# Start-up of a four-layer low-rank-adapter kernel: index table ahead of x, adapter factors two units earlier, projection one row earlier

## Chip, cores and metric

The kernel runs on the 8 cores of one Trainium2 chip, one batch element per core, with no exchange between cores. The metric is the device time of the slowest core, in microseconds (us). Five engines of a core matter here: TensorE (PE, with its weight loads PEld), VectorE (DVE), ScalarE (ACT), GpSimd (POOL), and SyncE (SP), which issues the plain DMAs. POOL issues the indirect DMAs ("gathers"), which fetch rows that an index in SBUF picks.

## What is computed

Per batch element, x is 256 tokens by 1024 features. Four layers are added to it in turn, each with low-rank factors that an integer per batch element selects:

```
x = x + (x @ W.T + b + 2 * (x @ A0[id0]) @ B0[id0])                    # layer 0
g = x @ Wg.T + 0.5 * lora(x, Ag[id1], Bg[id1]);  u = the same with Wu   # layer 1, 2752 wide
x = x + (h @ Wd.T + 0.5 * lora(h, Ad[id1], Bd[id1]))  with h = silu(g) * u
x = x + (x @ B2[id2].T) @ A2[id2].T                                    # layer 2
x = x + (x @ B3[id3].T) @ A3[id3].T                                    # layer 3
```

Only layer 0's beginning is touched by the change.

## The kernel before

Everything is kept transposed: features on the 128 partitions, tokens along the free dimension. Weights come as 75 "units" of 128 x 1024 numbers, two units (1 MB) per DMA, into three `raw` slots. To get fp32 accuracy each unit, and x too, is split in two fp32r parts: ACT rounds it (`whi`, "hi"), DVE subtracts to get the rest (`wlo`, "lo"). PE multiplies hi with both halves of x at once (128x512) and lo with the high half (128x256): 16 matmuls for a unit of layer 0, a "row" below (`m` in the code; a row is one 128-feature tile of the output, and row m uses unit m).

The order of work on each engine is the order in which its block of code issues it. An engine waits only at semaphores (`wait_ge`), and what stands behind a waiting instruction on the same engine waits too.

The beginning goes as follows. SP issues x, the index table `ids_rule`, then the weight DMAs. POOL writes two constant tiles for PE's warm-up, zeroes eight tiles, and then waits for `rows_known`, that is, for DVE to have worked out in `find_rows()` which rows to gather; then it issues the gather of `a0` (128 rows of 512 B) and of `b0` (64 rows of 4 KB). PE runs warm-up matmuls on the constant tiles, whose results nobody reads, and then row 0 as soon as the first half of unit 0 is split. The first units are split in parts, `W_PARTS` in order: unit 0 in two halves, then units 1, 2 and 3 whole. `a0_hi`/`a0_lo` and `b0_hi`/`b0_lo` are the same split for the gathered factors.

PE computes `t0`, the projection of x on A0 (8 matmuls of 128x512, called proj below), behind row `FIRST_ADD - 1`. ACT and DVE turn `t0` into the adapter's rows `r0` (`round_rows` on ACT, `sum_rows` and `rows_of` on DVE). With `r0` and `b_first` PE closes each row by one matmul more, `add_b0`; rows that ran before `r0` was there are closed together behind row `FIRST_ADD`. Only a closed row can be read: DVE's `x1(m)` adds it to x.

Three pieces of layer 0's code set the order that the change touches: the loops `first_hi`/`first_lo` with `if n == A0_AT`, which put `a0` behind part n of `W_PARTS`; the lines behind them with `b0`, `unit_hi(RING)` (unit 4) and `round_rows`; and PE's loop over m. PE needs row 6's accumulator bank back from row 2, so it waits there for `x1_done`.

Of the kernel before, what the change touches and what calls it, by code (L numbers as in the profile page):

```python
# [16 lines left out]
TB, H, F, RANK = 256, 1024, 2752, 16  # L17
# [20 lines left out]
RING = 4  # L38
# [54 lines left out]
FOLD_AT = 9  # L93
FOLD_A_AT = 15
N_ZEROED = 8
FIRST_ADD = 3
WARM_UP = 72
WARM_BASE, WARM_STEP = 99, 365
WIDE = range(KH - 1)
HIDDEN_LAG = 2  # L100
AGU_AT = 2
A0_AT = 3


def bgu_part(f):
# [4 lines left out]
def adapted_layers(nc, x, bias_mask, ids_rule, weights, last_weights, a0, b0, agu, bgu, ad, ua2, v, bd, ur, s23,  # L110
                   out):
    with ExitStack() as ctx:  # L112
# [144 lines left out]

        @block.sync
        def _(sp):
            sp.dma_start(res[:], x).then_inc(x_in, 16)  # L260
            sp.dma_start(ids_rule_sb[:], ids_rule).then_inc(ids_in, 16)  # L261
            for q in range(N_LOADS):
                s = q % RAWS
                if q == 1:
                    sp.dma_start(bias_mask_sb[:], bias_mask).then_inc(bias_mask_in, 16)
                if q >= RAWS:
                    sp.wait_ge(split_done, split_count(2 * (q - RAWS) + 1))
                if 2 * q + 1 < N_UNITS:
                    sp.dma_start(raw[:, s, :], weights[q]).then_inc(raw_in[s], 16)
                else:  # L270
                    sp.dma_start(raw[:, s, 0:UNIT], last_weights).then_inc(raw_in[s], 16)
            for n, (a, b) in enumerate(OUT_PARTS):
                sp.wait_ge(x4_done, n + 1)
                sp.dma_start(out[:, a:b, :], res[:, a:b, :]).then_inc(out_done, 16)
            sp.wait_ge(out_done, 16 * len(OUT_PARTS))
# [51 lines left out]
        def _(act):  # L327
# [11 lines left out]
            def b0_hi():  # L339
                act.wait_ge(zeroed, N_ZEROED)  # L340
                act.wait_ge(gathered[G_B0], 16)
                rounded(b_first[0:GRP], b_raw[0:GRP]).then_inc(factor_hi, 1)
# [71 lines left out]
            def round_rows(t, n, rows=slice(0, P)):  # L414
                act.wait_ge(t_full, n)
                if n > T_0:
                    act.wait_ge(rows_ready, n - 1)
                if n < T_UV:
                    nc.scalar.activation(rows_sum[rows], t[rows, TB:2 * TB], ACT.Copy).then_inc(t_low, 1)
                    act.wait_ge(t_whole, n)  # L420
                    t = rows_sum
                rounded(rows_hi[rows], t[rows]).then_inc(t_rounded, 1)
# [52 lines left out]
            for n in range(len(W_PARTS)):  # L475
                first_hi(n)
                if n == A0_AT:
                    a0_hi()
            b0_hi()
            unit_hi(RING)  # L480
            round_rows(t0, T_0)
            unit_hi(RING + 1)
            for m in range(KH):
                if m < KH - 2:
# [35 lines left out]
        def _(dve):  # L520
# [155 lines left out]
            def find_rows():  # L676
# [10 lines left out]
                dve.wait_ge(scaled_ids, 2)  # L687
                nc.vector.tensor_tensor(bgu_rows[:], bgu_rows[:], bgu_rule[:, 1, :], ALU.add).then_inc(rows_known, 1)

            for n in range(len(X_PARTS)):  # L690
                first_x_lo(n)
                if n == 0:
                    find_rows()
            for n in range(len(W_PARTS)):
                first_lo(n)
                if n == A0_AT:
                    a0_lo()
            dve.wait_ge(bias_mask_in, 16)
            dve.wait_ge(zeroed, N_ZEROED)
            b0_lo()  # L700
            unit_lo(RING)
            sum_rows(t0, T_0)
            dve.wait_ge(t_rounded, T_0)
            rows_of(r0, rows_sum).then_inc(rows_ready, 1)
            unit_lo(RING + 1)
            for m in range(KH):
                x1(m)
# [49 lines left out]
        def _(pe):  # L757
# [32 lines left out]
            def add_b0(m):  # L790
                mm(x1_bank[m][:, 0:TB], b_first[:, tile(m)], r0[:], stop=True).then_inc(group_done, 1)

            pe.wait_ge(warm_made, 2)
            for _ in range(WARM_UP):
                mm(tgu[:, 0:TB], warm_w[:], warm_x[:], True, True)
            for m in range(KH):
                if m >= KH - 2:
                    pe.wait_ge(x1_done, m - 3)
                if m >= RING:
                    unit_ready(m)  # L800
                for k in range(KH):
                    if m < RING:
                        pe.wait_ge(split_done, sum((u, a) <= (m, k) for u, a, _ in W_PARTS))
                    if m == 0:
                        pe.wait_ge(x_split, part_of(X_PARTS, k) + 1)
                    if m in WIDE:
                        wide(x1_bank[m][:], m, k, x_both[:, k], k == 0)
                    else:
                        thrice(x1_bank[m][:, 0:TB], m, k, xhi[:, k, :], xlo[:, k, :], k == 0)
                if m == FIRST_ADD - 1:  # L810
                    pe.wait_ge(factor_done, F_A0)
                    pe.wait_ge(zeroed, N_ZEROED)
                    for k in range(KH):
                        ins = project(t0, a_first[:, k, :], x_both[:, k], k == 0, k == KH - 1)
                    ins.then_inc(t_full, 1)
                if m == FIRST_ADD:
                    pe.wait_ge(factor_done, F_B0)
                    pe.wait_ge(rows_ready, T_0)
                    for late in range(FIRST_ADD):
                        add_b0(late)  # L820
                if m >= FIRST_ADD:
                    add_b0(m)
# [212 lines left out]
```

## Time and profile before

| | us |
|---|---|
| three timed runs: median (lowest to highest) | 245.65 (245.22 to 246.02) |
| the profiled execution, its own time | 246.19 |
| its span on the slowest core (core 5), first to last instruction | 244.4 |
| its spans on the other cores | 242.2 to 243.7 |
| PE busy on core 5 | 235.2 (96% of the span) |
| DVE, ACT, POOL busy on core 5 | 161.1, 128.1, 18.6 |

The span runs from a core's first instruction to its last; the metric adds 246.19 - 244.4 = 1.79 us around it. Times inside a core count from the start of its own span. A busy PE is not PE at full speed: its clock can be granted at half (1.2 GHz) or at full (2.4 GHz), which the profile shows as 0.50 and 1.00.

### The profile page before, as it was taken

How to read it: one execution, taken by the hardware profiler on the slowest of the kernel's cores; microseconds unless marked ns; L12 is line 12 of the kernel's file. 1: busy time of each engine (PE TensorE's matmuls, PEld its weight loads, DVE VectorE, ACT ScalarE, POOL GpSimd, SP SyncE). 2: the span in 40 equal slices, each digit the busy share in tenths (PEclk: the TensorE clock that was granted, in tenths of full speed). 3: DMA queues.
4: the chain of work that ended last, by engine and by line, in shares of the span. 5: the costliest groups of instructions: out<-in, count | busy, mean ns of one | idle time of the engine just before them, and what ended most of it. 6: DMA issues, size and time to landing. Idle time of an engine off the chain costs nothing.

```text
span 244.4 us, 3571 instructions; the slowest of 8 cores (242.2 to 244.4 us)
## 1 busy us (share of the span) xinstructions
PE 235.2 (96%) x1406; PEld 209.3 (86%) x1406; DVE 161.1 (66%) x249; ACT 128.1 (52%) x209; POOL 18.6 (8%) x32
## 2 busy tenths in 40 slices
PE   7979999999999999999999999999999999999981
PEld 7968889888888888888888888888988888888971
DVE  0454799779866687657888665966946565566224
ACT  2355466368755567545777546755744443433010
POOL 6201011004410100000200000000000000000000
PEclk9979999999999999999999999999999999999996
DMA  6998377706997385444597443455554446500004
GB/s 161 263 300 247 145 239 251 283 0 214 270 298 292 118 302 177 174 172 130 178 262 272 177 150 134 181 186 182 177 212 174 172 172 192 206 36 0 3 0 172
DMA packets 7552, 44.43 MB, mean 182 GB/s; under 512 B 1184, under 2 KB 1440, under 8 KB 2800
## 3 DMA queue, kind: packets, MB, share of 16 engines
q1 hardware_dynamic: 6480, 40.39, 48.9%
q0 software_dynamic: 1056, 3.82, 5.8%
q8 instruction: 11, 0.18, 0.3%
q14 instruction: 5, 0.04, 0.1%
HBM read 43.16 MB, written 1.05 MB: 181 GB/s over the span
## 4 chain that ended last, share of the span: by engine, by line
PE 92%; DMA 4%; DVE 1%; ACT 0%; SPq 0%; DVEq 0%; issue 0%
PE acc L759 84%; PE proj L759 7%; DMA raw<-in_weights 4%; DVE res L752 1%; DVE wlo L522 0%; ACT whi L329 0%; DVEq L112 0%; DVE r_uv L614 0%; SPq L261 0%; ACT rows_hi L329 0%; SPq L260 0%
## 5 line engine op out<-in xcount | busy, mean ns | idle before, releaser
L759 PE MATMUL acc<-x_both,whi 128*128 128x512 f32 (+1 forms) x408 | 140.8, 388 | 1.8 <-DVE wlo L522 1.8
L759 PE MATMUL acc<-x_both,wlo 128*128 128x256 f32 x392 | 110.5, 282 | 0.0
L522 DVE TENSOR_TENSOR wlo<-raw,whi 128x1024 fp32r<-128x1024 f32 (+1 forms) x73 | 88.1, 1208 | 26.4 <-ACT whi L329 26.4
L759 PEld LDWEIGHTS acc<-x_both,whi 128*128 128x128 f32 x408 | 76.1, 189 | 16.3 <-DVE wlo L522 2.0
L329 ACT ACTIVATE whi<-raw 128x1024 fp32r<-128x1024 f32 (+1 forms) x73 | 75.6, 1040 | 18.0 <-PE acc L759 14.1
L759 PEld LDWEIGHTS acc<-x_both,wlo 128*128 128x128 f32 x392 | 74.9, 191 | 1.3
L759 PE MATMUL acc<-act_both,whi 128*128 128x512 f32 (+1 forms) x189 | 59.6, 370 | 0.0
L759 PE MATMUL acc<-act_both,wlo 128*128 128x256 f32 x168 | 47.0, 280 | 0.0
L759 PEld LDWEIGHTS acc<-act_both,whi 128*128 128x128 f32 x189 | 34.1, 188 | 5.8
L759 PEld LDWEIGHTS acc<-act_both,wlo 128*128 128x128 f32 x168 | 31.7, 189 | 0.1
L329 ACT ACTIVATE x_both<-res 128x256 fp32r<-128x256 f32 (+2 forms) x19 | 8.8, 473 | 37.0 <-DVE res L637 16.7
L443 ACT ACTIVATE hidden<-acc 128x256 f32<-128x256 f32 x21 | 8.1, 384 | 22.3 <-PE acc L759 22.2
L648 DVE TENSOR_TENSOR hidden<-acc,hidden 128x256 f32<-128x256 f32 x21 | 8.9, 423 | 15.2 <-ACT hidden L443 15.2
L522 DVE TENSOR_TENSOR x_both<-res,x_both 128x256 fp32r<-128x256 f32 (+2 forms) x19 | 9.3, 493 | 12.9 <-ACT x_both L329 12.9
L436 ACT ACTIVATE gate_act<-acc 128x256 f32<-128x256 f32 x21 | 8.0, 379 | 13.7 <-PE acc L759 13.5
L648 DVE TENSOR_TENSOR gate_act<-acc,gate_act 128x256 f32<-128x256 f32 x21 | 8.9, 422 | 5.5 <-ACT gate_act L436 5.3
L759 PE MATMUL proj<-warm_x,warm_w 128*128 128x256 f32 x72 | 10.4, 314 | 1.4 <-POOL warm_x L294 1.4
L759 PEld LDWEIGHTS proj<-warm_x,warm_w 128*128 128x128 f32 x72 | 10.2, 223 | 1.4 <-POOL warm_x L294 1.4
L655 DVE TENSOR_TENSOR hidden<-gate_act,hidden 128x256 f32<-128x256 f32 x21 | 8.9, 426 | 2.6 <-DVE hidden L648 0.5
L329 ACT ACTIVATE act_both<-hidden 128x256 fp32r<-128x256 f32 x21 | 8.8, 418 | 3.1 <-DVE hidden L655 1.8
L450 ACT ACTIVATE gate_act<-gate_act 128x256 f32<-128x256 f32 x21 | 8.6, 409 | 2.2 <-DVE gate_act L648 2.1
L522 DVE TENSOR_TENSOR act_both<-hidden,act_both 128x256 fp32r<-128x256 f32 x21 | 8.8, 418 | 0.0
(115 smaller groups left out, 151.6 us busy)
## 6 DMA issues: line engine op xcount, KB each, us to landing
raw<-in_weights SPq DMA_DIRECT2D x36, 1024.0 KB, 5.1
res<-in_x SPq DMA_DIRECT2D x1, 1024.0 KB, 7.5
out_y<-res SPq DMA_DIRECT2D x3, 256.0 KB, 2.7
raw<-in_last_weights SPq DMA_DIRECT2D x1, 512.0 KB, 3.2
out_y<-res SPq DMA_DIRECT2D x2, 128.0 KB, 2.7
bgu_raw<-in_bgu,bgu_rows POOLq DMA_INDIRECT x4, 6.9
ids_rule_sb<-in_ids_rule SPq DMA_DIRECT2D x1, 15.0 KB, 7.6
bias_mask_sb<-in_bias_mask SPq DMA_DIRECT2D x1, 5.0 KB, 10.6
```

What stands on the lines that cost most here:

```text
L329: return nc.scalar.activation(dst, src, ACT.Copy, scale=scale)
L436: nc.scalar.activation(gate_act[:, f % 2, :], acc[2 * (f % 2)][:, TB:2 * TB], ACT.Copy).then_inc(gate_low, 1)
L443: nc.scalar.activation(hidden[:, f % 2, :], acc[2 * (f % 2) + 1][:, TB:2 * TB], ACT.Copy).then_inc(up_low, 1)
L450: nc.scalar.activation(gate, gate, ACT.Silu).then_inc(silu_done, 1)
L522: return nc.vector.tensor_tensor(dst, src, hi.bitcast(F32), ALU.subtract)
L648: nc.vector.tensor_tensor(dst, acc[2 * (f % 2) + up][:, 0:TB], dst, ALU.add).then_inc(up_whole if up else gate_whole, 1)
L655: nc.vector.tensor_tensor(hidden[:, f % 2, :], gate_act[:, f % 2, :], hidden[:, f % 2, :], ALU.mult).then_inc(prod_done, 1)
L752: nc.vector.tensor_tensor(y, out_bank[part_of(OUT_PARTS, a)][:, 0:(b - a) * TB], y, ALU.add).then_inc(x4_done, 1)
L759: return pe.matmul(dst, stationary, moving, start=start, stop=stop)
```

## The change

SP issues the index table ahead of x. DVE runs `find_rows()` before it waits for x at all, so POOL's wait for `rows_known` stands behind its zeroing alone. `a0`'s split moves from behind unit 2 to behind unit 1, `b0`'s from behind unit 3 to behind unit 2. `round_rows` and `sum_rows`/`rows_of` move ahead of unit 4, so units 4 and 5 come behind them. PE's projection moves from behind the third row to behind the second (it is tied to `m == 1` now), and `FIRST_ADD` falls from 3 to 2, so that three rows instead of four are closed together. The warm-up becomes 64 matmuls, then a wait for the first weights to land, then 10 more.

```diff
-FIRST_ADD = 3
-WARM_UP = 72
+FIRST_ADD = 2
+WARM_UP = 64
+WARM_AGAIN = 10
...
-A0_AT = 3
+A0_AT = 2
+B0_AT = 3
...
+            sp.dma_start(ids_rule_sb[:], ids_rule).then_inc(ids_in, 16)
             sp.dma_start(res[:], x).then_inc(x_in, 16)
-            sp.dma_start(ids_rule_sb[:], ids_rule).then_inc(ids_in, 16)
...
                 if n == A0_AT:
                     a0_hi()
-            b0_hi()
+                if n == B0_AT:
+                    b0_hi()
+            round_rows(t0, T_0)
             unit_hi(RING)
-            round_rows(t0, T_0)
             unit_hi(RING + 1)
...
+            find_rows()
             for n in range(len(X_PARTS)):
                 first_x_lo(n)
-                if n == 0:
-                    find_rows()
             for n in range(len(W_PARTS)):
                 first_lo(n)
                 if n == A0_AT:
                     a0_lo()
-            dve.wait_ge(bias_mask_in, 16)
-            dve.wait_ge(zeroed, N_ZEROED)
-            b0_lo()
-            unit_lo(RING)
+                if n == B0_AT:
+                    dve.wait_ge(bias_mask_in, 16)
+                    dve.wait_ge(zeroed, N_ZEROED)
+                    b0_lo()
             sum_rows(t0, T_0)
             dve.wait_ge(t_rounded, T_0)
             rows_of(r0, rows_sum).then_inc(rows_ready, 1)
+            unit_lo(RING)
             unit_lo(RING + 1)
...
             pe.wait_ge(warm_made, 2)
-            for _ in range(WARM_UP):
-                mm(tgu[:, 0:TB], warm_w[:], warm_x[:], True, True)
+            warm_up(WARM_UP)
+            pe.wait_ge(raw_in[0], 16)
+            warm_up(WARM_AGAIN)
...
-                if m == FIRST_ADD - 1:
+                if m == 1:
                     pe.wait_ge(factor_done, F_A0)
                     pe.wait_ge(zeroed, N_ZEROED)
```

The start of PE's program, before. `proj<-warm_x,warm_w` are the warm-up matmuls, `acc<-x_both,whi` is the first matmul of row 0, and the brackets name the semaphores that an instruction waits for:

```order
L759 MATMUL proj<-warm_x,warm_w 128x256 [waits warm_made]
L759 MATMUL proj<-warm_x,warm_w 128x256 x71
L759 MATMUL acc<-x_both,whi 128x512 [waits x_split,split_done]
L759 MATMUL acc<-x_both,wlo 128x256
```

The same place in the change:

```order
L762 MATMUL proj<-warm_x,warm_w 128x256 [waits warm_made]
L762 MATMUL proj<-warm_x,warm_w 128x256 x63
L762 MATMUL proj<-warm_x,warm_w 128x256 [waits raw_in0]
L762 MATMUL proj<-warm_x,warm_w 128x256 x9
L762 MATMUL acc<-x_both,whi 128x512 [waits x_split,split_done]
```

The last ten warm-up matmuls now wait for the first weight DMA (`raw_in0`), and row 0 stands behind them.

ACT from the first weights to unit 4, before. `whi<-raw` rounds a unit (128x512: half of unit 0), `a_first` and `b_first` are the gathered factors (`gathered0`, `gathered1`), `rows_sum` and `rows_hi` are the two steps of `round_rows`:

```order
L329 ACTIVATE whi<-raw 128x512 [waits raw_in0] x2
L329 ACTIVATE whi<-raw 128x1024 [waits raw_in0]
L329 ACTIVATE whi<-raw 128x1024 [waits raw_in1]
L329 ACTIVATE a_first<-a_raw 128x8x48 [waits gathered0]
L329 ACTIVATE whi<-raw 128x1024 [waits raw_in1]
L329 ACTIVATE b_first<-b_raw 64x1024 [waits gathered1,zeroed]
L329 ACTIVATE whi<-raw 128x1024 [waits unit_used,raw_in2]
L419 ACTIVATE rows_sum<-proj 128x256 [waits t_full]
L329 ACTIVATE rows_hi<-rows_sum 128x256 [waits t_whole]
```

The same place in the change:

```order
L331 ACTIVATE whi<-raw 128x512 [waits raw_in0] x2
L331 ACTIVATE whi<-raw 128x1024 [waits raw_in0]
L331 ACTIVATE a_first<-a_raw 128x8x48 [waits gathered0]
L331 ACTIVATE whi<-raw 128x1024 [waits raw_in1]
L331 ACTIVATE b_first<-b_raw 64x1024 [waits gathered1,zeroed]
L331 ACTIVATE whi<-raw 128x1024 [waits raw_in1]
L421 ACTIVATE rows_sum<-proj 128x256 [waits t_full]
L331 ACTIVATE rows_hi<-rows_sum 128x256 [waits t_whole]
L331 ACTIVATE whi<-raw 128x1024 [waits unit_used,raw_in2] x2
```

Each factor stands one unit earlier, so that unit 2 now waits behind `a0` and unit 3 behind `b0`; units 4 and 5 wait behind `t_full`, the projection's end. DVE's order follows ACT's.

## Rows read from the trace of the kernel before

**Rows 1.** The page, busy time: us (share of span) and instructions by engine.

```profile
PE 235.2 (96%) x1406; PEld 209.3 (86%) x1406; DVE 161.1 (66%) x249; ACT 128.1 (52%) x209; POOL 18.6 (8%) x32
```

**Rows 2.** Spans of the cores and mean granted TensorE clock.

```profile
core 0: 243.4 us, clock 0.990
core 1: 243.7 us, clock 0.991
core 2: 243.6 us, clock 0.997
...
core 4: 243.2 us, clock 0.992
core 5: 244.4 us, clock 0.985
...
core 7: 243.2 us, clock 0.995
```

**Rows 3.** Core 5, PE by time: start, us, work; in brackets idle before, releaser.

```profile
9.78 2.08 PE L759 MATMUL proj<-warm_x,warm_w 128*128 128x256 f32 x16
13.68 0.50 PE L759 MATMUL acc<-x_both,whi 128*128 128x512 f32 x1 [1.82 <-DVE wlo L522]
...
23.79 2.03 PE L759 MATMUL proj<-x_both,a_first 128*128 128x512 f32 x8
...
28.43 0.64 PE L759 MATMUL acc<-r,b_first 128*128 128x256 f32 x4
...
238.30 0.95 PE L759 MATMUL acc<-r_uv,b_first 128*128 128x256 f32 x6 [1.08 <-DVE r_uv L614]
```

**Rows 4.** Core 7, PE by time.

```profile
13.62 0.50 PE L759 MATMUL acc<-x_both,whi 128*128 128x512 f32 x1 [1.67 <-DVE wlo L522]
236.81 0.95 PE L759 MATMUL acc<-r_uv,b_first 128*128 128x256 f32 x6 [1.08 <-DVE r_uv L614]
```

**Rows 5.** Core 5 by stretch: busy us of PE, PEld, DVE, ACT, POOL; clock, DMA, GB/s.

```profile
4.00:5.00 1.00, 1.00 (x7) 1.00 (x7) 0.00 (x0) 0.00 (x0) 0.84 (x1) 1.00 1.17 336
...
6.00:7.00 1.00, 1.00 (x10) 1.00 (x10) 0.00 (x0) 0.00 (x0) 0.00 (x0) 1.00 1.08 165
...
16.00:18.00 2.00, 2.00 (x8) 1.71 (x7) 0.75 (x1) 1.06 (x1) 0.00 (x0) 0.50 0.93 281
```

**Rows 6.** Core 1, PE's one wait after the first matmul, before the last stage.

```profile
19.62 0.50 PE L759 MATMUL acc<-x_both,whi 128*128 128x512 f32 x1 [0.29 <-DVE wlo L522]
```

**Rows 7.** Core 2, PE's two waits between the warm-up and the last stage.

```profile
19.02 0.50 PE L759 MATMUL acc<-x_both,whi 128*128 128x512 f32 x1 [0.61 <-DVE wlo L522]
33.61 0.50 PE L759 MATMUL acc<-x_both,whi 128*128 128x512 f32 x1 [0.60 <-DVE res L624]
```

**Rows 8.** Core 5, ACT and DVE by time.

```profile
8.24 2.10 ACT L329 ACTIVATE x_both<-res 128x512 fp32r<-128x512 f32 x3 [6.00 <-DMA res<-in_x]
...
12.27 2.10 ACT L329 ACTIVATE whi<-raw 128x512 fp32r<-128x512 f32 x3 [1.93 <-DMA raw<-in_weights]
...
16.16 1.06 ACT L329 ACTIVATE whi<-raw 128x1024 fp32r<-128x1024 f32 x1 [1.79 <-DMA raw<-in_weights]
...
18.50 0.53 ACT L329 ACTIVATE a_first<-a_raw 128x384 fp32r<-128x384 f32 x1 [1.28 <-DMA a_raw<-in_a,row_of]
...
21.94 1.06 ACT L329 ACTIVATE b_first<-b_raw 64x1024 fp32r<-64x1024 f32 x1 [1.97 <-DMA b_raw<-in_b,row_of]
...
23.14 1.28 DVE L531 SCALAR_TENSOR_TENSOR b_first<-b_first,bias_mask_sb,b_raw 64x1024 fp32r<-64x1024 f32 x1 [1.91 <-ACT b_first L329]
...
27.18 0.48 DVE L614 SCALAR_TENSOR_TENSOR r<-rows_hi,bias_mask_sb,rows_sum 128x256 fp32r<-128x256 f32 x1 [0.48 <-ACT rows_hi L329]
```

**Rows 9.** Core 5, POOL by time.

```profile
3.58 1.26 POOL L301 MEMSET ad_f<- 128x1408 f32 x1
10.17 1.10 POOL L282 DMA_INDIRECT a_raw<-in_a,row_of  x1 [5.33 <-DVE row_of L682]
...
11.54 1.26 POOL L282 DMA_INDIRECT b_raw<-in_b,row_of  x1 [0.27 <-issue]
```

More of the change, by code:

```diff
@@ L791, in add_b0, with warm_up @@
                 mm(x1_bank[m][:, 0:TB], b_first[:, tile(m)], r0[:], stop=True).then_inc(group_done, 1)
+            def warm_up(n):
+                for _ in range(n):
+                    mm(tgu[:, 0:TB], warm_w[:], warm_x[:], True, True)
             pe.wait_ge(warm_made, 2)
-            for _ in range(WARM_UP):
-                mm(tgu[:, 0:TB], warm_w[:], warm_x[:], True, True)
+            warm_up(WARM_UP)
+            pe.wait_ge(raw_in[0], 16)
+            warm_up(WARM_AGAIN)
             for m in range(KH):
```

## The prediction

> **What bounds the kernel now.** I read the busy times first: PE is busy for 235.2 of 244.4 us, 96% of the span [rows 1]. A bound like that can give time back at three places only: before PE's first useful matmul, in the few gaps after it, and in what its clock loses. So next I read PE by time on each core. On core 5, the slowest, warm-up matmuls end at 11.86, row 0 starts at 13.68 after 1.82 us of idle, and from there PE has no gap that the trace lists until the last stage, where it waits 1.08 for the rows of layers 2 and 3 [rows 3]. Core 7 is alike, with 1.67 idle [rows 4]. The reader is to see how constant the stretch in between is: from the first useful matmul to the last stage core 7 takes 236.81 - 13.62 = 223.19 us. Core 5 takes 238.30 - 13.68 = 224.62. The difference, 1.43, is the clock: core 5 runs at half clock from 16 to 18 us [rows 5], behind its idle. Core 7, with 0.15 less idle, shows a mean clock of 0.995 against 0.985 [rows 2].
>
> What sets 13.68? ACT rounds the first half of unit 0 from 12.27 on, and it waited for the weights' DMA to land [rows 8]; 1.41 later, behind ACT's and DVE's halves of the split, PE starts. So a core's time is the landing of its first weights, plus 1.41, plus 223.2, plus what gaps and clock cost, plus the tail.
>
> The other cores have gaps, not clock loss. Core 1 waits 0.29 at 19.62 for the low part of unit 2 [rows 6]. Core 2 waits 0.61 there, and 0.60 at 33.61 for x1, since row 6 needs the bank that row 2 leaves [rows 7].
>
> **The change, part by part.**
>
> *Index table ahead of x.* The two DMAs change places in SP's queue and the first weights stay third, so what lies ahead of them stays the same. x goes out some 0.4 later, one issue. It landed at 8.24 and its split on ACT took 2.10, so ACT was idle for 1.93 before 12.27 [rows 8]; that hides it. If the cover were gone it would cost those 0.4. Cost 0.
>
> *Gathers earlier.* POOL's zeroing ends at 3.58 + 1.26 = 4.84; `a0`'s gather was issued at 10.17 after 5.33 of idle, `b0`'s at 11.54 [rows 9]. With the table at the head of the queue I take 4.84 and 6.21 for them. It cannot be earlier, and a start anywhere up to 10.17 costs nothing as long as the factors are there in time. From issue to use took 18.50 - 10.17 = 8.33 for `a0` and 21.94 - 11.54 = 10.40 for `b0` [rows 8, 9], so they come at about 13.2 and 16.6. ACT comes to `a0` behind unit 1, at 12.27 + 2.10 = 14.4, and to `b0` behind unit 2, at 16.16 + 1.06 = 17.2 [rows 8]. Both are there. With 1.2 us or more to spare on `a0` and 0.6 on `b0`, no unit waits.
>
> What the gathers cost is their bytes. They now run beside x and the first weights, on which PE's start hangs. Above, all 320 KB (64 + 256) ahead of the first weights at 281 GB/s [rows 5] cost 1.17 us. Below, nothing: from x to the first weights took 12.27 - 8.24 = 4.03, and from these to the second weights, the stretch in which the gathers were issued before, 16.16 - 12.27 = 3.89, no longer [rows 8]. A gain is excluded here, as bytes are only added. I take `a0`'s 64 KB alone, 64 KB / 281 GB/s = 0.23, since `b0` followed `a0` by 3.4 us (18.50 to 21.94), so that its data come when the first weights have largely been sent. The Trainium skill's page "DMA: Bandwidth & Descriptors" (section "Issuing engines are not separate DMA queues") speaks against the change: DMAs of all issuing engines share the same 16 DMA engines and interleave. By that rule all of the 320 KB may come ahead, and the sum would be 0.94 higher; the row of 3.89 against 4.03 does not show such a price.
>
> *Warm-up 64, wait, 10.* Sixteen took 2.08, that is 0.13 each [rows 3]. Eight fewer end 1.04 sooner, at 10.82 on core 5. The weights land at 12.27 + 0.23 = 12.50, so the idle is 1.68 (1.45 with no delay). Then ten run for 1.30, and end 0.11 before row 0 could start at landing + 1.41: they cost nothing at full clock. At half clock they would take 2.60 and cost 1.19. The idle of 1.82 becomes one of 1.45 to 1.68. Of the two late cores shown, 1.82 lost clock and 1.67 did not; I take it that the clock holds, which gives back 1.43 on core 5.
>
> *Projection behind row 1.* The same eight matmuls (2.03) stand between rows 1 and 2 instead of 2 and 3 [rows 3], no time by itself. Unit 2 is needed 2.03 later than before, which takes away the waits of 0.29 and 0.61. The new risk is at the closing of three rows behind row 2. From the projection's end (23.79 + 2.03 = 25.82) to `r0`'s end (27.18 + 0.48 = 27.66) took 1.84, and a row fills 28.43 - 25.82 = 2.61 [rows 3, 8], so 0.77 is left if DVE and ACT are free. On DVE, `sum_rows` stands behind unit 3's low part: unit 2 rounded at 17.2, then unit 2, `b0` and unit 3 on DVE at no more than 1.28 each [rows 8] make 21.1. The projection ends at 13.68 + 0.23 + 2 * 2.61 + 2.03 = 21.2. So they meet, and 0.7 is left. Units 4 and 5 then come behind `r0`, at about 24 and 26, while PE has row 3 and row 4 to do: covered.
>
> *Rows closed earlier.* DVE's `x1` chain starts a row sooner, so core 2's 0.60 goes. Nothing more can come of it, as PE does not wait further on.
>
> **Sum**, for each core that could be slowest: its span less its own waits, plus 0.23. Core 1: 243.7 - 0.29 + 0.23 = 243.64. Core 0: 243.4 + 0.23 = 243.63. Core 5: 244.4 - 1.43 + 0.23 = 243.20. Cores 4 and 7: 243.43. Core 2: 243.6 - 1.21 + 0.23 = 242.62 [rows 2]. The slowest, 243.64, and 1.79 around the span make **245.4**. This is 0.8 below the profiled execution (246.19), but only 0.2 (0.1%) below the median of 245.65: what the profiled one lost to the clock, the median had mostly not lost.
>
> **Rivals.** 0.3%, 0.74 us, is about what a measurement of this kernel can tell from no change: 244.9 and 246.4 are the limits.
>
> *A, slower: the first weights come late.* All 320 KB go ahead: 243.41 (core 1 without waits) + 1.17 + 1.79 = 246.4. The idle before the ten warm-ups is then 1.45 + 1.17 = 2.62. It decides from a delay of 0.37 on, where the idle is back at 1.82: then core 5 may lose its clock again, 244.4 + 1.17 + 1.79 = 247.4. For it: bytes do move into the stretch that PE's start hangs on. Against it: 3.89 against 4.03. Chance 0.14.
>
> *B, faster: the first weights come early.* On core 5 the DMA rate falls from 336 to 165 GB/s between 6 and 7 us, with the engines busy (1.08) [rows 5]; that is when the table's 128 rows of 120 B follow x. If at the head of the queue they fill time in which nothing flows yet, one such microsecond gives 0.5, on all cores 243.41 - 0.5 + 1.79 = 244.7. Against it: they still stand ahead of the weights in the same queue. Chance 0.20.
>
> *C: PE waits for `r0` behind row 2.* Each us over the 0.7 costs one. With `b0` 1.2 later than I take it: 0.5, that is 245.9. Chance 0.07.
>
> *D: the clock falls anyway.* The warm-up's split changes nothing for a core like core 5: 244.4 + 0.23 + 1.79 = 246.4. The 0.15 between losing and holding is thin evidence. Chance 0.09.
>
> **Numbers.** The forecast has 0.50, with a range of its own of 244.9 to 246.0 (no delay, core 4 or 0 slowest: 245.2; delay to 0.5: 245.7; a few tenths between executions). Faster by over 0.3%: 0.15 of B and 0.07 of the forecast's lower edge, 0.22. Slower: 0.11 of A and 0.05 of D, 0.16. Within: 0.62. From 244.6 to 246.5 leaves out some 0.08 of B below and 0.10 of A above.
>
> **What would show it.** `a0`'s gather at about 4.9; no wait of ACT ahead of `a_first` or `b_first`; first weights at most 0.4 later than x's landing allows, by 12.1 to 12.7 on the late cores; ten warm-ups ending just before row 0, clock 1.00 throughout on the late cores; no PE gap at unit 2, at `add_b0`, or at row 6; 223.2 between first matmul and last stage on all cores. Wrong if first weights move by more than half a microsecond either way, or if ACT stands at `b_first` while unit 3 is late.

## The result, and the profile after

The change takes 245.09 us (median of 20 runs) against 245.78 of the kernel before (18 runs). Two more runs of before, of 271 and 274 us, and six in the experiments' sessions fell in a slower state that some executions of a kernel show, and are left out of all times, spans and ratios below. The ratio is 0.9976, with a 95% interval of 0.9965 to 0.9988: 0.24% (0.6 us) faster, which can be told from no change in this many runs, but stays within the 0.3% that the prediction called no change. 245.4 was forecast. So the number came out; the rows show that two of the steps behind it did not.

The page of the profiled execution (244.78 us) first, busy time by engine:

```profile
PE 234.5 (97%) x1408; PEld 208.8 (86%) x1408; DVE 161.1 (66%) x249; ACT 128.0 (53%) x209; POOL 20.4 (8%) x32
```

It answers to [rows 1]: PE is the bound as before. The cores, to be set beside [rows 2]:

```profile
core 1: 242.9 us, clock 0.992
...
core 4: 242.9 us, clock 0.991
core 5: 242.3 us, clock 0.995
...
```

No core stands at 0.985 now; the lowest is 0.991. The mean span of a core is 242.58 in the 20 runs of the change, and that of the slowest core 243.34. For before the record has spans only from the experiments' sessions: 242.84 and 243.76 (33 runs on the first chip).

Next PE by time on core 4, one of three cores of equal span, to be set beside [rows 3]: start, duration, work, and in brackets the idle before it with its releaser.

```profile
12.15 1.46 PE L762 MATMUL proj<-warm_x,warm_w 128*128 128x256 f32 x10 [0.56 <-DMA raw<-in_weights]
13.54 0.50 PE L762 MATMUL acc<-x_both,whi 128*128 128x512 f32 x1
...
23.71 0.28 PE L762 MATMUL acc<-x_both,wlo 128*128 128x256 f32 x1
24.21 0.59 PE L762 MATMUL acc<-r,b_first 128*128 128x256 f32 x3 [0.23 <-DVE r L617]
```

The ten warm-up matmuls end where row 0 begins, as forecast. (Where the weights land early, they cost something: on cores 0 and 7 the 64 are still running then, and row 0 starts 1.59 and 2.25 behind ACT's first use of the weights instead of 1.41. Neither is the slowest core.) At 24.21 there is a wait of which the profiled execution of before has only 0.24, on one core: PE stands at the closing of the three rows until DVE has made `r0`. Core 2 (0.40 listed) and core 0 have it too; core 0:

```profile
23.28 0.60 PE L762 MATMUL acc<-r,b_first 128*128 128x256 f32 x3 [0.44 <-DVE r L617]
```

Why `r0` is late is seen in ACT and DVE by time on core 4, to be set beside [rows 8]:

```profile
12.12 2.10 ACT L331 ACTIVATE whi<-raw 128x512 fp32r<-128x512 f32 x3 [1.62 <-DMA raw<-in_weights]
14.66 0.53 ACT L331 ACTIVATE a_first<-a_raw 128x384 fp32r<-128x384 f32 x1 [0.43 <-DMA a_raw<-in_a,row_of]
18.12 1.06 ACT L331 ACTIVATE whi<-raw 128x1024 fp32r<-128x1024 f32 x1 [2.93 <-DMA raw<-in_weights]
19.08 1.04 ACT L331 ACTIVATE b_first<-b_raw 64x1024 fp32r<-64x1024 f32 x1
...
21.25 0.38 ACT L421 ACTIVATE rows_sum<-proj 128x256 f32<-128x256 f32 x1 [0.17 <-PE proj L762]
```

```profile
21.55 1.21 DVE L525 TENSOR_TENSOR wlo<-raw,whi 128x1024 fp32r<-128x1024 f32 x1
22.69 0.41 DVE L613 TENSOR_TENSOR rows_sum<-proj,rows_sum 128x256 f32<-128x256 f32 x1
23.58 0.49 DVE L617 SCALAR_TENSOR_TENSOR r<-rows_hi,bias_mask_sb,rows_sum 128x256 fp32r<-128x256 f32 x1 [0.49 <-ACT rows_hi L331]
```

ACT has its half of the projection ready at 21.25 + 0.38 = 21.63, but DVE comes to it at 22.69 only, because unit 3's low part stands ahead. And that is late because the second weights landed late: ACT waits for them until 18.12. Over the eight cores ACT's first use of the second weights is at 17.3 on the mean, against 16.2 before. The first weights did not move that way: 11.62 against 11.76.

What was ahead of them is seen in the DMA packets by queue. This is POOL's queue on core 5, from the start of the span to ACT's first use of the second weights, before (to 16.16) and after (to 16.83): packets, MB, share of the engines.

```profile
q0 software_dynamic: 18, 0.05, 1.8%
```

```profile
q0 software_dynamic: 112, 0.33, 8.3%
```

All of the gathers' 0.33 MB lie ahead of the second weights now, on every core (before, 0.09 MB on the mean). Only 0.09 MB of them lie ahead of the first weights: although the gathers are issued at 5.0 and 6.4, their first bytes move at 9.6 to 10.3, some 5 us behind the issue, and so they did before (issue at 8.2 to 10.2, first bytes at 13.1 to 15.5).

POOL on core 4, beside [rows 9], shows the gathers where the prediction put them:

```profile
5.01 1.10 POOL L284 DMA_INDIRECT a_raw<-in_a,row_of  x1 [0.17 <-issue]
...
6.42 0.90 POOL L284 DMA_INDIRECT b_raw<-in_b,row_of  x1 [0.30 <-issue]
```

And core 5 by stretch, beside [rows 5] (busy us of PE, PEld, DVE, ACT, POOL; clock; DMA; GB/s): the clock stays at 1.00 from 16 to 18 us. The low DMA rate now stands at the start, and from 6 to 7 us, where it was 165 GB/s, it is 352.

```profile
4.00:5.00 1.00, 1.00 (x8) 1.00 (x8) 0.00 (x0) 0.00 (x0) 0.84 (x1) 1.00 0.50 156
6.00:7.00 1.00, 1.00 (x11) 1.00 (x10) 0.00 (x0) 0.00 (x0) 0.73 (x2) 1.00 1.00 352
...
16.00:18.00 2.00, 2.00 (x13) 1.72 (x12) 0.07 (x1) 1.17 (x2) 0.00 (x0) 1.00 1.05 307
```

On the mean of eight cores the rate between 2 and 5 us fell from 281 to 154 GB/s, and between 5 and 8 us rose from 222 to 324: the stretch of low rate lies ahead of x now, not behind it. That the table's short rows make it is not shown: on core 5 they are all sent by 2.3 us, and from 4 to 5 us the rate is still 156.

**Where the time came from.** Core 1's first matmul and last stage:

```profile
13.69 0.50 PE L762 MATMUL acc<-x_both,whi 128*128 128x512 f32 x1
...
236.46 0.95 PE L762 MATMUL acc<-r_uv,b_first 128*128 128x256 f32 x6 [1.08 <-DVE r_uv L617]
```

Between them lie 222.77 us. The prediction had 223.19 from [rows 4] as the stretch without a gap, the same on all cores. It is not constant: 0.42 went from a stretch in which no idle was listed. I found it by the distance from the start of one matmul to the start of the next. Row 6 on core 7 before, and on core 5 after, each the last matmul ahead of the closing one, the closing matmul, and row 6's first:

```profile
32.94 0.28 PE L759 MATMUL proj<-x_both,wlo 128*128 128x256 f32 x1
33.05 0.28 PE L759 MATMUL proj<-r,b_first 128*128 128x256 f32 x1
33.45 0.50 PE L759 MATMUL acc<-x_both,whi 128*128 128x512 f32 x1
```

```profile
32.17 0.28 PE L762 MATMUL proj<-x_both,wlo 128*128 128x256 f32 x1
32.28 0.28 PE L762 MATMUL proj<-r,b_first 128*128 128x256 f32 x1
32.40 0.40 PE L762 MATMUL acc<-x_both,whi 128*128 128x512 f32 x1
```

After, row 6 starts 0.12 behind the closing matmul. Before, it started 0.40 behind it: PE stood for 0.28, and lost about 0.1 more at the next matmul. No bracket says so, because a matmul is shown for 0.28 while the next one can start after 0.11: the part of a wait that lies before the shown end of the matmul ahead is not idle time to the profile, and the 0.12 that is left (33.33 to 33.45) is less than any idle listed here. What released it stands on DVE, core 7 before, the end of the third `x1`:

```profile
32.97 0.42 DVE L624 TENSOR_TENSOR res<-acc,res 128x256 f32<-128x256 f32 x1
```

It ends at 33.39, and PE starts at 33.45. Counted this way, **all eight** cores of before waited at row 6 (by 0.75, 0.13, 0.76, 0.22, 0.13, 0.12, 0.18 and 0.28, cores 0 to 7, mean 0.32, and some 0.1 each behind it); of the change none does. On two of them, cores 0 and 2, the wait was listed even so; the prediction shows core 2's, but core 0's it passed over:

```profile
33.19 0.50 PE L759 MATMUL acc<-x_both,whi 128*128 128x512 f32 x1 [0.59 <-DVE res L624]
```

For the two profiled executions, means over eight cores: first matmul at 13.17 before and 13.16 after; from there to the last stage 223.65 and 222.88; from there to the end 6.48 and 6.38. So 0.77 of the 0.88 came out of the middle: 0.42 at row 6, 0.16 at unit 2 (0.45, 0.76 and 0.10 on cores 1, 2 and 6 by starts) and 0.18 by core 5's clock (1.43 / 8), less 0.19 for the new closing waits (0.60, 0.55 and 0.38 by starts on cores 0, 2 and 4). Of the 0.2 that is left, 0.07 are the matmuls behind the waits at unit 2 and core 0's wait of 0.24 at the closing before; the rest I did not place. Of the 0.88 the many runs show only 0.26: the profiled execution of before was one of the longer ones (246.19), the clock loss above all, and that of the change one of the shorter (244.78).

### The profile page after: what moved, and what is told of

It is laid out like the page before. It is cut to its first block, busy times and chain, and to the rows that moved or that the text cites. A ratio compares the mean times of both kernels' runs of the same rounds, so it can differ in the third digit from the quotient of the medians.

```text
span 242.9 us, 3575 instructions; the slowest of 8 cores (241.6 to 242.9 us)
## 1 busy us (share of the span) xinstructions
PE 234.5 (97%) x1408; PEld 208.8 (86%) x1408; DVE 161.1 (66%) x249; ACT 128.0 (53%) x209; POOL 20.4 (8%) x32
## 3 DMA queue, kind: packets, MB, share of 16 engines
HBM read 43.16 MB, written 1.05 MB: 182 GB/s over the span
## 4 chain that ended last, share of the span: by engine, by line
PE 87%; DMA 6%; DVE 3%; ACT 1%; SPq 1%; issue 0%; DVEq 0%
PE acc L762 80%; PE proj L762 7%; DMA raw<-in_weights 6%; DVE wlo L525 1%; DVE res L755 1%; DVE b_first L534 1%; ACT whi L331 0%; ACT rows_hi L331 0%; DVEq L114 0%; DVE r L617 0%; DVE r_uv L617 0%; SPq L267 0%; SPq L263 0%; SPq L271 0%; SPq L262 0%
## 5 line engine op out<-in xcount | busy, mean ns | idle before, releaser
L762 PE MATMUL acc<-x_both,whi 128*128 128x512 f32 (+1 forms) x408 | 139.1, 384 | 0.0
L762 PEld LDWEIGHTS acc<-x_both,wlo 128*128 128x128 f32 x392 | 74.1, 189 | 1.3
L762 PE MATMUL proj<-warm_x,warm_w 128*128 128x256 f32 x74 | 11.6, 328 | 2.0 <-POOL warm_x L296 1.4
L762 PEld LDWEIGHTS proj<-warm_x,warm_w 128*128 128x128 f32 x74 | 11.2, 236 | 2.2 <-POOL warm_x L296 1.4
```

The lines of the kernel that those rows point to most:

```text
L762: return pe.matmul(dst, stationary, moving, start=start, stop=stop)
```

## The experiments

Two theories of the gain. **R (rows)**: it comes from the adapter's rows, made and closed earlier, so that PE no longer waits at row 6 and unit 2. **C (clock)**: it comes from the split warm-up, which keeps the clock (this is not the prediction's rival C). And of what it gives back, **L (landing)**: the earlier gathers' bytes push the second weights, and with them `r0`, behind the closing. The first four ran on one chip together (before: 245.57), the last four on another (before: 245.67). The ratios are against before in the same session; the change itself did not run there, so a span compared with its 242.58 is compared across sessions (before has 242.84 and 242.86 in the two). Besides the times I use each run's spans and clocks: the mean span of a core, and how many core-executions (one core in one run) show a mean clock of 0.986 or less. Before has 9 of 480 of these (on both chips), the change 0 of 160. The count is a lower bound: a core that loses its clock at row 0 can show up to 0.990 (core 3 of the kernel with the first weights in halves).

### The warm-up's split alone

To the kernel before, nothing but the split:

```diff
-WARM_UP = 72
+WARM_UP = 64
+WARM_AGAIN = 10
...
+            pe.wait_ge(raw_in[0], 16)
+            for _ in range(WARM_AGAIN):
+                mm(tgu[:, 0:TB], warm_w[:], warm_x[:], True, True)
```

> The kernel before with nothing changed but the warm-up: 64 matmuls, wait for the first weights, 10 more. Theory R (rows): the gain is PE's wait for x1 ahead of row 6, which all eight cores pay before the change (matmul spacing 0.13 to 0.76 too long there), and the waits for unit 2. Then this kernel keeps both waits and gains only what a falling clock had cost: 245.5 to 245.9, 0 to 0.4 below the kernel before. Theory C (clock): the gain is the warm-up split. Then this kernel shows all of it, 245.0 to 245.2, and no core with half clock behind the warm-up.

Measured: 245.47, ratio 0.9993 (0.9975 to 1.0012); mean span 242.78 against 242.84. No core-execution of 96 lost its clock. Row 6 is late on all cores as in the kernel before; core 1, PE:

```profile
31.89 0.28 PE L760 MATMUL proj<-r,b_first 128*128 128x256 f32 x1
32.65 0.51 PE L760 MATMUL acc<-x_both,whi 128*128 128x512 f32 x1 [0.47 <-DVE res L625]
```

It starts 0.76 behind the closing matmul, of which 0.64 is wait, though 0.47 is listed. So the split takes nothing from row 6, and the mean span differs by 0.06 only; 9 of 480 cores at 1.43 would be 0.03: R, not C.

This run shows a third wait of the old order, at the closing, where `b0` comes late. On core 6, its slowest, ACT waits until 22.74 for `b0` to land, and PE stands at the closing for 1.49 listed (core 2 for 0.52):

```profile
27.80 0.71 PE L760 MATMUL acc<-r,b_first 128*128 128x256 f32 x4 [1.49 <-DVE r L615]
```

### The change without the split

```diff
-WARM_UP = 64
-WARM_AGAIN = 10
+WARM_UP = 72
...
-            pe.wait_ge(raw_in[0], 16)
-            warm_up(WARM_AGAIN)
```

> The changed kernel with the old warm-up (72 matmuls in one piece, no wait for the weights). Theory R: nearly the whole gain stays, 245.1 to 245.4, with now and then a core that loses 1.4 us to half clock. Theory C: the gain is gone, 245.7 to 246.0, and in the profile one or more cores show half clock behind an idle of over 1.7 us.

Measured: 245.16, ratio 0.9986 (0.9967 to 1.0006). The mean span is 242.52, that of the change within 0.06; the slowest core's is 243.53 against 243.34, and 6 of 96 core-executions are down at 0.984 to 0.986. They lie in the four longest of the 12 runs (245.82 to 246.53). Row 6 and unit 2 have no wait; the closing waits are there, one row of core 5:

```profile
23.19 0.59 PE L761 MATMUL acc<-r,b_first 128*128 128x256 f32 x3 [0.26 <-DVE r L616]
```

So the rows' part of the change holds the gain of the mean core, and the split takes away the occasional slow core; that it is worth 0.19 on the slowest is within the scatter (0.2) of the two means. An idle time ahead of row 0 is no sure sign of a lost clock: core 3 of this run stood idle for 1.97, longer than the 1.82 of [rows 3], and its clock stayed at 1.00 from 12 to 18 us.

```profile
14.08 0.50 PE L761 MATMUL acc<-x_both,whi 128*128 128x512 f32 x1 [1.97 <-DVE wlo L524]
```

### The early gathers alone

To the kernel before, the table ahead of x and `find_rows()` first; factors, rows and warm-up stay where they were.

```diff
+            sp.dma_start(ids_rule_sb[:], ids_rule).then_inc(ids_in, 16)
             sp.dma_start(res[:], x).then_inc(x_in, 16)
-            sp.dma_start(ids_rule_sb[:], ids_rule).then_inc(ids_in, 16)
...
+            find_rows()
             for n in range(len(X_PARTS)):
                 first_x_lo(n)
-                if n == 0:
-                    find_rows()
```

> The kernel before with the index table ahead of x and the rows to gather worked out before x, nothing else; a0 and b0 are still split behind units 2 and 3 and projected behind row 2. Theory R: a loss. The gathers' 320 KB now lie ahead of the second weights, which land about 1.1 us later (mean of the cores 16.2 before, 17.3), while row 2 still stands directly behind row 1: PE waits for unit 2 on most cores, 0.4 to 1.2 us, and the time is 246.0 to 246.9. The first weights land as before (mean 11.6 to 11.9). Theory D (DMA: early gathers or the table's move are what gains): 245.0 to 245.4 with first weights landing earlier.

Measured: 246.32, ratio 1.0033 (1.0016 to 1.0050): slower, and the mean span is 0.85 longer. This is the run in which the price of the gathers is seen bare. ACT and PE of core 5:

```profile
11.21 2.10 ACT L329 ACTIVATE whi<-raw 128x512 fp32r<-128x512 f32 x3 [1.16 <-DMA raw<-in_weights]
...
17.83 1.06 ACT L329 ACTIVATE whi<-raw 128x1024 fp32r<-128x1024 f32 x1 [4.52 <-DMA raw<-in_weights]
```

```profile
20.20 0.50 PE L758 MATMUL acc<-x_both,whi 128*128 128x512 f32 x1 [1.67 <-DVE wlo L522]
```

The second weights come 6.62 behind the first ones here, where [rows 8] has 3.89, and PE waits for unit 2 on six of eight cores (by starts 1.83, 1.71, 1.60, 1.52, 0.43, 0.14). The gathers alone lose; the projection behind row 1, whose 2.03 stand between row 1 and unit 2, is what pays for them. The mean span of the change without the split is 1.17 shorter than this one.

The gathers alone also give something. `b0` is there when ACT comes to it on all eight cores, `r0` is ready 1.85 behind the projection's end on all eight (before, 1.85 to 2.71), no core waits at the closing, and at row 6 the wait is 0.12 to 0.14 on every core instead of 0.12 to 0.76. And they cost clock: 7 of 88 core-executions are at 0.986 or less, with the change without the split 13 of 184, against 9 of 480 before. So the split is needed with the early gathers more than without them.

No run has the rows' new order with the gathers where they were, so what the two are worth apart is shown from this side only.

### Closing behind row 3, projection still behind row 1

To the change:

```diff
-FIRST_ADD = 2
+FIRST_ADD = 3
```

> The changed kernel with the rows closed together behind row 3 again instead of row 2 (four together); the projection stays behind row 1. Theory R with the closing wait as its price: the waits at the closing (0.38 to 0.60 on three of eight cores) are gone, x1 starts 0.8 to 1.0 later, row 6 still has 0.3 us to spare, so 244.7 to 245.0, 0.1 to 0.4 below the changed kernel's 245.1. Rival: the earlier closing itself is what gives row 6 its bank in time; then the spacing ahead of row 6 is too long again by 0.2 or more on all cores and the time is 245.3 to 245.6.

Measured: 244.83 (nine runs), ratio 0.9976 (0.9954 to 0.9998), the same as that of the change; mean span 242.32, which is 0.26 less than the change. PE of core 4, the closing (four rows now) and row 6:

```profile
25.96 0.64 PE L762 MATMUL acc<-r,b_first 128*128 128x256 f32 x4
...
32.19 0.28 PE L762 MATMUL proj<-r,b_first 128*128 128x256 f32 x1
32.30 0.40 PE L762 MATMUL acc<-x_both,whi 128*128 128x512 f32 x1
```

No wait at either place on any core: from first matmul to last stage all eight take 222.56 to 222.77. So the closing waits cost about a quarter of a microsecond on the mean core (0.19 in the change's profiled execution), though the times do not tell the two kernels apart, and `x1` is in time for row 6 even when the rows are closed one row later: row 6 hangs on how early DVE has `r0`, not on where PE closes.

### `b0` ahead of unit 2

To the change, the other way to have `r0` earlier:

```diff
-B0_AT = 3
+B0_AT = 2
```

> The changed kernel with b0 split ahead of unit 2 instead of behind it. The closing waits of the changed kernel come from DVE's queue: unit 2, b0, unit 3, then the rows, all behind the second weights' landing. If b0 lands some 0.4 ahead of those weights, as issue plus 10.4 says, its 1.27 on DVE lies partly ahead of their landing, the rows come 0.3 earlier, the closing waits of 0.38 to 0.60 shrink to 0 to 0.3, and the time is 244.9 to 245.1. If b0 lands later than the second weights, unit 2 waits for it instead: 245.2 to 245.6.

Measured: 245.22, the second of the two cases, ratio 0.9994 (0.9981 to 1.0007); mean span 242.73, 0.15 more than the change. ACT and PE of core 1:

```profile
17.40 1.06 ACT L331 ACTIVATE b_first<-b_raw 64x1024 fp32r<-64x1024 f32 x1 [2.30 <-DMA b_raw<-in_b,row_of]
18.36 1.99 ACT L331 ACTIVATE whi<-raw 128x1024 fp32r<-128x1024 f32 x2
```

```profile
21.07 0.50 PE L762 MATMUL acc<-x_both,whi 128*128 128x512 f32 x1 [0.90 <-DVE wlo L525]
```

The closing waits are gone, but ACT now stands at `b0`, which lands at 16.2 to 17.6, with unit 2 behind it, and PE is late at unit 2 on four cores (0.27 to 1.05 by starts). The wait has moved to the place that it was kept from.

### `b0` gathered twice

To the change, a second gather of the same 256 KB into a tile that nobody reads. It measures L by itself:

```diff
+            pool.indirect_dma_start(
+                out=b_again[:], out_offset=None, in_=b0,
+                in_offset=bass.IndirectOffsetOnAxis(ap=row_of[0:GRP, G_B0:G_B0 + 1], axis=0)).then_inc(again_in, 16)
```

> The changed kernel with b0 gathered a second time into a spare tile (256 KB more, right behind the first; read by nobody). Theory L (late bytes): the gathers' bytes lie between the first and the second weights. Then the first weights land as before (mean of the cores 11.4 to 11.9), the second 0.6 to 1.0 later than 17.3, the rows come as much later, and PE waits 0.7 to 1.4 at the closing behind row 2 on most cores: 245.7 to 246.2. Rival A of the prediction (bytes ahead of the first weights): these land 0.4 or more later (mean over 12.1) and the time rises with them.

Measured: 245.51, ratio 1.0003 (0.9987 to 1.0019); mean span 242.89, 0.31 more than the change. The second weights are used at 17.88 on the mean, 0.6 later than in the change (17.32; with the early gathers, the change without the split and the closing behind row 3 the mean is 16.94 to 17.52); the first weights at 11.79, within the spread. The second gather of `b0` is issued 0.30 behind the first. Core 2, ACT and PE:

```profile
18.29 1.06 ACT L337 ACTIVATE whi<-raw 128x1024 fp32r<-128x1024 f32 x1 [3.52 <-DMA raw<-in_weights]
```

```profile
24.38 0.59 PE L768 MATMUL acc<-r,b_first 128*128 128x256 f32 x3 [0.42 <-DVE r L623]
```

PE waits at the closing on six cores instead of three (0.29 to 0.76). The mechanism of L is shown: more gathered bytes, later second weights, later `r0`. The time is a little under what I expected, and so are the waits; cores 4 and 5 have none.

### The first weights in two halves

Here PE's start is attacked, which neither kernel moved. To the closing behind row 3, the first 1 MB by two DMAs with a semaphore each, so that unit 0 need not wait for unit 1:

```diff
-FIRST_ADD = 2
-WARM_UP = 64
+FIRST_ADD = 3
+HALVED = (0,)
+WARM_UP = 48
...
+                if q in HALVED:
+                    sp.dma_start(raw[:, s, 0:UNIT], weights[q][:, 0:UNIT]).then_inc(even_in[q], 16)
+                    sp.dma_start(raw[:, s, UNIT:2 * UNIT], weights[q][:, UNIT:2 * UNIT]).then_inc(raw_in[s], 16)
...
-                act.wait_ge(raw_in[u // 2], 16)
+                act.wait_ge(even_in[u // 2] if u % 2 == 0 and u // 2 in HALVED else raw_in[u // 2], 16)
...
-            pe.wait_ge(raw_in[0], 16)
+            pe.wait_ge(even_in[0], 16)
```

> The changed kernel with the rows closed behind row 3, and the first 1 MB of weights fetched by two DMAs, unit 0 first, each with a semaphore of its own; PE's second warm-up and unit 0's split wait for unit 0 alone; 48 warm-up matmuls instead of 64, so that they end before. If a core's time is the landing of what row 0 needs plus a constant, row 0 starts about 1.7 earlier (mean first matmul 11.4 to 11.9 instead of 13.1). Unit 2 then comes 0.4 to 0.9 late, as the second weights do not land earlier: 243.7 to 244.4. If something else holds row 0 (x's split, or a DMA of half the size that lands no earlier): 244.7 to 245.1.

Measured: 244.45, ratio 0.9954 (0.9934 to 0.9973), a little over what I expected. PE of core 2, row 0 and unit 2:

```profile
11.47 0.50 PE L767 MATMUL acc<-x_both,whi 128*128 128x512 f32 x1 [0.64 <-DVE wlo L530]
...
19.73 0.50 PE L767 MATMUL acc<-x_both,whi 128*128 128x512 f32 x1 [0.47 <-DVE wlo L530]
```

First matmuls are at 11.31 to 12.55. But the second weights did not come earlier, so unit 2 is late on cores 0 and 2 (0.78 and 0.63 by starts), unit 1 on cores 0 and 4 (0.29, 0.42), and on cores 1 and 3 the clock is at half in row 0. There PE stands idle once more behind the ten warm-ups, for 1.29 and 1.22, since x is not split yet when the weights are there.

### The first four units apart

The same with `HALVED = (0, 1)`, so that unit 2 need not wait for unit 3 either.

```diff
-HALVED = (0,)
+HALVED = (0, 1)
```

> As the kernel with the first weights in halves, and the second 1 MB in halves too, so that units 0 to 3 land one by one. Row 0 starts as early (11.4 to 11.9), unit 2 lands about 1.7 ahead of unit 3, so PE has no wait for unit 2: 243.1 to 243.8, 0.4 to 0.8 below the kernel with the first weights in halves. If the wait for unit 2 there is not for its landing, both are the same.

Measured: **244.09** (seven runs), ratio 0.9946 (0.9926 to 0.9965): 0.5% faster than the kernel before, and the best of all. ACT and PE of core 2:

```profile
7.43 2.10 ACT L336 ACTIVATE x_both<-res 128x512 fp32r<-128x512 f32 x3 [5.20 <-DMA res<-in_x]
9.47 1.15 ACT L336 ACTIVATE whi<-raw 128x512 fp32r<-128x512 f32 x2
...
15.16 1.06 ACT L336 ACTIVATE whi<-raw 128x1024 fp32r<-128x1024 f32 x1 [1.56 <-DMA raw<-in_weights]
```

```profile
11.46 0.50 PE L767 MATMUL acc<-x_both,whi 128*128 128x512 f32 x1 [0.51 <-DVE wlo L530]
...
234.22 0.95 PE L767 MATMUL acc<-r_uv,b_first 128*128 128x256 f32 x6 [1.08 <-DVE r_uv L622]
```

From first matmul to last stage this core takes 222.76, nothing lost, and it starts at 11.46. Unit 2 waits on no core. The first half now lands while ACT still splits x (7.43 + 2.10 = 9.53), so x is what PE's start hangs on here, as on most of the cores (row 0 starts 1.87 to 2.01 behind ACT's first use of the weights, before 1.41); that is why the mean first matmul is at 11.96 and not at the 11.4 to 11.9 that I had expected, and the time is 0.3 over the expected range. Two cores lose something: core 0 waits 0.60 for unit 1, and core 5's clock is at half in row 0, behind a 1.98 wait for the weights:

```profile
10.75 1.62 PE L767 MATMUL proj<-warm_x,warm_w 128*128 128x256 f32 x8 [1.98 <-DMA raw<-in_weights]
```

## Why the prediction was right, and where its steps were not

**The number.** 245.4 forecast, 245.09 measured: the case to which I gave 0.50, with a small gain (0.2 against a median of 245.65 forecast; 0.6 by the ratio measured). The error, 0.3, is as large as the gain that was forecast. But the sum was right by luck, because two steps that failed went opposite ways: more was gained at row 6 than the sum had, and something was lost at the closing that the sum did not have.

**Step that failed: "Rows closed earlier ... Nothing more can come of it, as PE does not wait further on."** PE did wait, at row 6, on all eight cores, by 0.42 on the mean with what follows. I had taken the brackets for the full list of PE's waits, and had not read them all: core 0's 0.59 was listed, but the sum has core 0 at 243.4 with no wait to give back (with it, 243.04; core 1's 243.64 stays the slowest). The other six waits are too short to be listed. The "223.2 between first matmul and last stage on all cores" was itself a stretch with such a wait in it: without it, 222.77. The cause is a chain through DVE: projection, `r0`, units 4 and 5, then `x1` three times, with another unit's low part behind each. From the projection's end to the end of the third `x1` it takes 9.03 to 9.04 on all eight cores of the run with the early gathers alone, and 9.03 to 9.89 before, never less; PE's own work in between is some 0.1 shorter, so PE always came too early to row 6. With the projection a row sooner PE has 2.6 more to do in the same time. What exceeds the 9.03 before has another cause, a late `r0`: up to 0.86 later behind the projection, where `b0` had landed late and DVE was still at it and unit 4. That part the early gathers take away by themselves. The runs show it without exception: row 6 is late on 24 of 24 cores of the three profiled kernels with the projection behind row 2 (before, the split alone, the early gathers alone), and on none of 56 of the seven with it behind row 1. These seven also have `r0` ahead of unit 4, and no run has one without the other; but with the early gathers alone DVE stood idle for 0.91 to 2.90 behind unit 4 and ahead of `sum_rows` on every core, so that unit 4 was in nobody's way there, and row 6 was late all the same.

**Step that failed: the closing, "0.7 is left".** It took the second weights as landing at 16.16 still. I had weighed the gathers' bytes against the *first* weights only, and found 0.23; their main price is on the second ones, 1.1 us on the mean of the two profiled executions. The slack went, and PE waits for `r0` on three cores. This is rival C's place and mechanism, except that not a late `b0` but late second weights push DVE; that rival was given 0.07 as a case of its own, while in truth it happened inside the forecast. The row behind it was there to be read: 256 KB / 281 GB/s is 0.93, close to the 1.1 measured, and the same division that gave `a0` its 0.23. The bytes had to go ahead of something, and the 5 us from issue to first byte put them behind most of the first weights.

**The first weights, 0.23.** Mis-sized, if it is there at all: first use is at 11.76 and 11.41 on the mean with the old order (before, the split alone) and at 11.43 to 11.81 in six executions with the new one, mean 11.67. That is 0.08 more, with a spread of 0.35 or more in either. By bytes the term was not too large: 0.09 MB of the gathers lie ahead of the first weights, a little more than `a0`. The Trainium skill's page "DMA: Bandwidth & Descriptors" (section "Issuing engines are not separate DMA queues") was weighed as the reason for 0.94 more here. That DMAs of all engines interleave agrees with the traces (from 9.5 to 16 us on core 5 SP's queue moves 1.64 MB and POOL's 0.33), but what the gathers stood in the way of was the second weight DMA: in the run with `b0` twice 256 KB more moved the second weights by 0.6 and the first ones by nothing that can be told. Rival A did not occur.

**The table ahead of x, 0.** Right: x is used 0.75 later on the mean (8.00 against 7.25; 0.4 of it is the issue, the rest is in the stretch of low rate), and ACT still waits for the weights behind it. From x to the first weights takes 3.6 instead of 4.5. So the time that rival B looked for is found behind x, but it is lost ahead of x, and the gain did not come.

**Gathers, landing.** Issued at 5.01 and 6.42 (4.84 and 6.21 forecast). `a0` held ACT for 0.43 on core 4 (0.58 and 0.65 on cores 5 and 7), which the prediction had excluded and which is hidden behind the wait for the second weights; `b0` was there when ACT came to it. The two are needed later than forecast, with the second weights.

**The clock.** Right that the split keeps it (0 of 160, with the split alone 0 of 96, without it 6 of 96), right that the median of before had mostly not lost it (9 of 480). Rival D did not occur. But the step from idle time to clock, 1.82 lost and 1.67 held, does not hold as a rule: an idle of 1.97 held it in the change without the split, and one of 1.99 lost it with the early gathers alone.

**Unit 2.** The waits are gone, as said. But the margin went to the gathers: without the projection behind row 1 they would have cost up to 1.83 there.

**Open.** The latest core's first weights are used at 12.53 to 13.21 in the six new-order executions, and at 12.27 and 12.16 in the two of the old order. Whether the order does that can't be told from so few. Against it: the four late cores of the profiled change (one of each pair, below) use them at 12.22 on the mean, those of before at 12.19, and over all runs the distance from the mean to the slowest span did not grow (0.92 before, 0.76 after). The clock that cores of the halved kernels still lose, with 48 warm-ups ahead of the wait, was not worked on further.

## What to carry to other kernels

Take a bound engine's constant stretch as constant only after you have looked at the distance between starts where something is waited for: on a pipelined engine waits of a few tenths show no idle. When transfers move earlier, follow their bytes to the transfer that they now stand ahead of, which need not be the one that lands next, and ask which engine's order hangs on it. And where an engine's start hangs on a large first transfer of which it needs half, two transfers with a semaphore each were worth about as much again here (0.54% with the rest, against 0.24%) as all the reordering behind it.

## What the runs showed of the hardware that was not expected

- A matmul shown at 0.28 us can be followed after 0.11, so a wait of up to some 0.17 at its end leaves no idle time, and a listed one is short by about that: 0.64 by starts against 0.47 listed, 0.38 against 0.23.
- A gather's bytes do not move for some 5 us behind its issue: issued at 5.0 us, its first packets are at 9.6 to 10.3 on the eight cores of the change; issued at 8.2 to 10.2, at 13.1 to 15.5 before.
- 256 KB gathered in 64 rows of 4 KB, issued 0.3 behind another such gather while the 1 MB weight DMAs run, pushed the second of these by 0.6 us and left the first where it was.
- From the end of the projection to the third `x1`, a chain through three engines, eight cores agreed within 0.02 us (9.03 to 9.04) where nothing that came from memory was late in it.
- Cores 0 and 1, 2 and 3, 4 and 5, 6 and 7 don't start alike: in each of five profiled executions (before, after, the split alone, the early gathers alone, closing behind row 3) the cores of a pair start unequal, and which one is behind changes from run to run. By 12 us that one has moved 170 to 380 KB less than its neighbour (before: 2610 against 2895 on cores 1 and 0), and it uses its first weights 0.5 to 2.0 us later. The start of one core alone says little, then.
- With the index table (15 KB in 128 short rows) ahead of x the mean DMA rate is 154 GB/s from 2 to 5 us and 324 from 5 to 8; with x ahead of it, 281 and 222. The cause is open.
- PE's granted clock stood at half (1.2 GHz) after 1.82 us of idle ahead of row 0 on one core, and after 1.98 on another in spite of ten warm-up matmuls behind the idle; after 1.67 and 1.97 on two more, without such matmuls, and after 2.19 on one with the ten behind it, it stayed at full (2.4 GHz). The idle time alone does not tell.
